# Segment scan: value projections of two pairs of heads in one matmul, and fewer semaphore waits on TensorE

## The edit

Values of two neighbouring items (an even one and the next) are projected together. The even step takes token groups 0 and 1 of both, the odd step groups 2 and 3, so each step has two matmuls of 256 columns in place of four of 128. ScalarE's copy out of PSUM, one in each step, now takes two groups of two items. Its wait for the place in `uu` is that of the later item. Six waits of TensorE in a step of the pipeline are left out, each implied by another wait that stays; two of them remain in a few steps only (`yt_c` for the first pair of a segment, `mu` before the update in the last steps).

```diff
                     def values(p):
                         free_bank(pe, "v", p)
-                        col = 2048 + p % PAIRS * P
-                        for g in range(BG):
-                            ins = pe.matmul(ps[:, bank_of("v", p), g * P:(g + 1) * P], xT[:, p // PAIRS % 2, g * P:(g + 1) * P], V["wqkv"][:, col:col + P],
+                        first = p - p % 2
+                        col = 2048 + first % PAIRS * P
+                        two = ps[:, bank_of("v", p), :].rearrange("p (n g d) -> p n g d", n=2, g=2)
+                        for k in range(2):
+                            g = 2 * (p % 2) + k
+                            ins = pe.matmul(two[:, :, k], xT[:, p // PAIRS % 2, g * P:(g + 1) * P], V["wqkv"][:, col:col + 2 * P].rearrange("p (n d) -> p n d", n=2),
                                             start=True, stop=True)
                         ins.then_inc(G["vp"], 1)
...
                     def project_out(p):
                         wait(pe, "otc", p + 1)
-                        wait(pe, "yt_c", p // PAIRS)
                         h = p % PAIRS
+                        if h == 0:
+                            wait(pe, "yt_c", p // PAIRS)
...
                             wait(pe, "mu", 2 * min(s - 5, PT - 1) + 1)
-                            wait(pe, "sgk", p + 1)
                             recall(p, 1, "kr_s")
...
-                            wait(pe, "mu", 2 * min(s - 5, PT - 1) + 2)
                             wait(pe, "add_d", 2 * p + 2)
                             score(p)
...
                             wait(pe, "kd", min(s - 1, PT))
-                            wait(pe, "sgq", p + 1)
                             recall(p, 0, "qr_s")
...
                             wait(pe, "qd", min(s - 1, PT))
-                            wait(pe, "sx", min(s, PT))
-                            wait(pe, "mu", 2 * p)
+                            if s > PT + 1:
+                                wait(pe, "mu", 2 * p)
                             wait(pe, "ud", p + 1)
                             update(p)
...
                         if s < PT:
+                            first = s - s % 2
                             wait(act, "vp", s + 1)
-                            wait(act, "up", s - PAIRS + 1)
-                            act.copy(uu[:, s % PAIRS, :, :, 0:DH], ps[:, bank_of("v", s), :].rearrange("p (g h d) -> p g h d", h=2, d=DH)).then_inc(G["v_c"], 1)
+                            wait(act, "up", first + 2 - PAIRS)
+                            to = uu[:, first % PAIRS:first % PAIRS + 2, 2 * (s % 2):2 * (s % 2) + 2, :, 0:DH].rearrange("p n g h d -> p n (g h) d")
+                            act.copy(to, ps[:, bank_of("v", s), :].rearrange("p (n c d) -> p n c d", n=2, d=DH)).then_inc(G["v_c"], 1)
```

## The program it belongs to

```python
def step(carry, inp):
    mem, z = carry
    q_s, k_s, v_s, qn_s, kn_s = inp
    scores = jnp.einsum('bhnd,bhmd->bhnm', q_s, k_s) * SCALE
    scores = jnp.where(mask, scores, -jnp.inf)
    sdpa = jnp.einsum('bhnm,bhmd->bhnd', jax.nn.softmax(scores, axis=-1), v_s)
    sq = elu1(qn_s)
    num = jnp.einsum('bhnk,bhkv->bhnv', sq, mem)
    den = jnp.einsum('bhnk,bhk->bhn', sq, z)[..., None]
    out = beta * (num / (den + 1e-06)) + (1.0 - beta) * sdpa
    sk = elu1(kn_s)
    prev_v = jnp.einsum('bhnk,bhkv->bhnv', sk, mem) / jnp.einsum('bhnk,bhk->bhn', sk, z)[..., None]
    mem = mem + jnp.einsum('bhnk,bhnv->bhkv', sk, v_s - prev_v)
    z = z + sk.sum(axis=2)
    return ((mem, z), out)
```

## Baseline

| What | Value |
|---|---|
| median of 3 runs | 3109.3 us (3105.91 to 3112.54) |
| profiled execution: time, span | 3109.39 us, 3107.6 us |
| busy over the span: TensorE, its weight loads | 2664.5 us (86%), 1513.6 us (49%) |
| busy over the span: VectorE, ScalarE, GpSimd | 2506.4 us (81%), 1875.9 us (60%), 1758.7 us (57%) |
| mean granted clock of TensorE | 0.936 |

### Profiler output for the unedited kernel

One profiled execution on the slowest core, in us unless ns is written; L12 is line 12 of the kernel. 1 busy time (PEld: TensorE's weight loads), 2 busy tenths in 40 slices (PEclk: granted clock), 3 DMA queues, 4 the chain that ended last, 5 costly groups with the idle time before them and its releaser, 6 DMA issues. The chain is left out here.

```text
span 3107.6 us, 129631 instructions
## 1 busy us (share of the span) xinstructions
PE 2664.5 (86%) x53553; PEld 1513.6 (49%) x53553; DVE 2506.4 (81%) x7598; ACT 1875.9 (60%) x3797; POOL 1758.7 (57%) x1988
## 2 busy tenths in 40 slices
PE   5887999999999999782331899999999998999998
PEld 2442333333333333372220666666666666666665
DVE  4677989999999999586606888888888888888887
ACT  5785999999999999630001555555455555555543
POOL 5883222222222222240063888888888888888886
PEclk9896999999999999895655999999999999999999
DMA  4676434444444443191023000000000000000000
GB/s 126 205 241 155 90 89 94 94 107 94 91 94 98 96 94 87 39 325 55 10 40 91 4 11 11 11 11 4 11 11 11 11 11 11 11 11 5 11 8 11
DMA packets 173633, 201.58 MB, mean 65 GB/s; under 512 B 31152, under 2 KB 134512, under 8 KB 172784
## 3 DMA queue, kind: packets, MB, share of 16 engines
q1 hardware_dynamic: 170480, 191.87, 23.8%
q0 software_dynamic: 2560, 1.35, 0.4%
HBM read 125.10 MB, written 67.24 MB: 62 GB/s over the span
## 5 line engine op out<-in xcount | busy, mean ns | idle before, releaser
L851 ACT ACTIVATE at_pA<-at_ps 128x512 f32<-128x512 f32 x1024 | 551.8, 614 | 57.8 <-DVE at_ps L903 51.1
L912 DVE CUSTOM_DVE_ANT_0 at_junk<-at_ps,w_cmask 128x512 f32<-128x512 f32 (+3 forms) x1024 | 463.4, 485 | 102.7 <-PE at_ps L754 95.4
L903 DVE TENSOR_TENSOR at_ps<-at_ps,w_ratio 128x128 f32<-128x128 f32 (+3 forms) x1024 | 451.2, 491 | 2.1 <-PE at_ps L748 0.5
L720 POOL TENSOR_SCALAR_AFFINE_SELECT at_pB<-at_pB 128x128 f32<-128x128 f32 x256 | 74.8, 292 | 640.4 <-ACT at_pB L857 638.3
L857 ACT ACTIVATE at_pB<-at_ps 128x512 f32<-128x512 f32 (+1 forms) x768 | 379.5, 531 | 53.0 <-PE at_ps L761 47.7
L2001 POOL TENSOR_TENSOR sc_rb<-sc_rb,v_sin 128x512 f32<-128x512 f32 x256 | 326.0, 1274 | 42.4 <-DVE sc_ra L2241 41.1
L2037 PE MATMUL sc_ps<-sc_xT,v_wqkv 128*128 128x512 f32 x512 | 287.2, 644 | 4.0 <-PEq L56 1.4
L748 PE MATMUL at_ps<-at_aq,at_ak 72*128 72x512 bf16 x1024 | 278.3, 388 | 0.2
L2200 ACT COPY sc_skN<-sc_ps 128x512 f32<-128x512 f32 x128 | 75.1, 587 | 324.8 <-PE sc_ps L2089 324.8
L1996 POOL TENSOR_TENSOR sc_sk<-sc_ee,sc_relu 128x512 f32<-128x512 f32 x128 | 165.4, 1293 | 180.8 <-ACT sc_ee L2191 180.7
L761 PE MATMUL at_ps<-at_bq,at_bk 75*128 75x512 bf16 (+3 forms) x1024 | 265.8, 302 | 1.5 <-ACT at_pB L857 0.9
(11 more groups left out here) (317 smaller groups left out, 5949.9 us busy)
## 6 DMA issues: line engine op xcount, KB each, us to landing
parts_scratch<-fr_parts SPq DMA_DIRECT2D x64, 384.0 KB, 4.1
at_bk<-parts_scratch SPq DMA_DIRECT2D x192, 96.0 KB
at_ak<-parts_scratch SPq DMA_DIRECT2D x192, 96.0 KB
v_scratch<-fr_v SPq DMA_DIRECT2D x32, 352.0 KB, 4.4
at_v<-v_scratch SPq DMA_DIRECT2D x32, 352.0 KB, 3.5
at_bq<-parts_scratch SPq DMA_DIRECT2D x128, 64.0 KB
at_aq<-parts_scratch SPq DMA_DIRECT2D x128, 64.0 KB
on_scratch<-at_on SPq DMA_DIRECT2D x32, 256.0 KB, 2.2
```

Of the source, the lines that this page charges most:

```text
L851: act.activation(pA[:, n % A_RING, j * S:(j + 1) * S], src, ACT.Exp).then_inc(exped, 1)
L903: dve.tensor_tensor(src[:, 0:wide], src[:, 0:wide], W["ratio"][:, S - wide:S], ALU.mult).then_inc(tilted, 1)
L912: ins = dve.tensor_tensor_reduce(junk[:, P * j * (j + 1) // 2:P * (j + 1) * (j + 2) // 2], src[:, col:col + wide], W["cmask"][:, S - wide: ...
```

## Forecast, written ahead of the run

TensorE was taken to bound the scan; values 4 to 5 us, waits 4 us and "issue" stalls 1 us, less perhaps 1 us where VectorE bounds, summed to about 9 to 10 us: 3099 us, range 3082 to 3109.

## Measured

About level: a run takes 0.31% less time than it did.

| Kernel | Median, us | Runs | Ratio to the kernel before, 95% interval |
|---|---|---|---|
| before | 3109.24 | 8 (3105.8 to 3113.57) | 1 |
| after | 3098.86 | 8 (3095.78 to 3106.04) | 0.9969 [0.9958, 0.9981] |

The change made the kernel faster by about 10 us, 0.3%. The profiled execution of after took 3102.11 us, with a span of 3100.2 us.

A forecast was written before the change was run, and what follows sets the result against it.

The forecast's parts named there:

- The bound: In the scan TensorE bounds, so its savings reach the end, less perhaps 1 us where VectorE bounds.
- The values: Projection of the values: four records of 256 columns for eight of 128 save 0.03 to 0.04 us a step, 4 to 5 us.
- The waits: Six TensorE waits left out a step: two counted as exposed, 0.03 us a step, 4 us in all.
- The "issue" stops: TensorE's idle time put down to "issue", mostly inside recall groups: fewer instructions shorten its 35.1 us by a few per cent, 1 us.
- The sum: Whole kernel: about 9 to 10 us saved, nearly all in steps that TensorE bounds, giving 3099 us.
- The other side: In the scan VectorE takes over the steps and the waits were all hidden: only about 2 us saved, 3107 us.
- the other rival: At TensorE's left-out waits: each costs 50 ns, so 38 us would be saved; no chance of its own given.

## Review

### Why the sum came out and three of its terms did not

**The main cause.** TensorE's queue in the scan is so dense with short matmuls that it waits for its own instructions. They come in blocks of 256, and in no trace did the first matmul of a block start sooner than 1.1 us after the transfer of the block had ended. In the kernel before TensorE stood still for 76.2 us of the 1410.3 us of the scan at these block boundaries, 61 us of it in the recalls and the scores. The change took about 13 of some 701 instructions out of a step, 6 blocks out of 350, and these stops fell to 65.1 us in one execution of the kernel after and 55.5 us in another. The shorter streaming of the values gave 2 to 3 us more, and about 10 us went back as longer waits of TensorE for VectorE (27.2 us before, 37.7 and 39.8 us after). The account for the first execution: -11.1 - 3.2 + 10.5 = -3.8 us, where its scan was 6.6 us shorter; for the second: -20.7 - 2.2 + 12.6 = -10.3 us, where it was 12.6 us shorter. The 2 to 3 us that are left in each are not traced to anything.

**The bound.** That TensorE bounds the scan and what it saves reaches the end held, but not as fully as was forecast: 1 us was set aside for VectorE, and it took back about 10 us.

**The values.** Forecast were 0.03 to 0.04 us a step, 4 to 5 us, from comparing eight records of 128 columns (1.09 us) with two records of 512 (1.05 us). Four records of 256 took 1.06 us, and over the scan the stretch from the values to the key recall fell from 138.3 to 135.1 us: 3.2 us. The mechanism was right and the size nearly so; what was missed is that the part also takes 8 instructions out of a step. With the values alone changed the kernel was faster by 0.33% [0.20%, 0.46%], 10 us, three times the streaming.

**The waits.** Forecast were 4 us, from two exposed waits a step at 15 to 17 ns, the pace of the small matmuls. This step failed: no stretch between the starts of two groups got shorter by a wait that went. From the query recall to the output projection, where one wait went, it is 0.79 us before and after; from the output projection to the transposes of the heads 0.96 us, and from there to the update 0.53 us, both unchanged too. With the waits left out alone the stretches to the key recall (1.09 us), the scores (0.49 us) and the query recall (1.06 us) kept their lengths as well. The slot of 15 to 17 ns was read off 53 matmuls of a recall in 0.79 us, but all 64 start in that time, 12 ns each. The price was off as well: with 16 wait instructions put ahead of the output projection, they followed each other at 106 ns, and the first 0.19 us of their 1.70 us were hidden behind the recall. One or two waits thus cost nothing at their place. Left out alone, the waits still gained 0.26% [0.15%, 0.37%], 8 us, and stops fell from 76.2 to 61.8 us.

**The "issue" stops.** Forecast was 1 us, "a few per cent" of 35.1 us in the recall groups, on the ground that fewer instructions shorten them. The direction was right and the term mis-sized: 11 to 21 us, and not in the recalls alone. Over the scan theirs stood at 39.0 us before and at 39.9 and 33.2 us in the two executions of after, those of the scores at 19.4 us and then at 12.2 and 11.4 us. An estimate could have been had from the trace before: if the scan ran all through at the pace of its instruction blocks, each of the 6 blocks saved would be worth 1410.3 / 350 = 4 us, 24 us together. It is no bound: with the waits left out alone 2.4 blocks were saved, 10 us by this estimate, and stops fell by 14 us in the one execution profiled.

**The sum.** Forecast were 9 to 10 us, and 3099 us; measured were 10.4 us, and 3098.86 us. That the sum came out is luck: the instruction stops, put far too low, and VectorE's share, put far too low too, cancelled in part, and an imagined gain at the waits stood in for the rest.

**The other side.** That VectorE would take over the steps, and only 2 us come through, did not happen, though TensorE's waits for it grew by 10 us. Nor did the other rival, 50 ns for each wait left out and 38 us in all: left out alone they gained 8 us.

**What speaks for the mechanism, and what stays open.** The stops inside a group lie at block boundaries in every kernel profiled, and one transfer of instructions stands ahead of each block. Where TensorE was held up elsewhere they shrank, with more blocks to fetch, not fewer: to 11.7 us with 16 extra wait instructions a step ahead of the output projection, to 26.1 us with the values in matmuls of 64 columns. So a stop is what the fetch of a block needs beyond the time that the queue takes for 256 instructions, and by that fewer instructions for the same work should shorten it; no run changed their number alone. Open is the share of each part: the values alone gave 10 us, the waits alone 8 us, both together 10 and 11.5 us on two chips, and intervals of 4 us to either side don't tell whether they add up. Nor was it parted whether leaving out a wait shortens the stops by the instruction that it saves or by the 106 ns that it holds the queue. And stops differed by 9.6 us between two executions of the same kernel, so their fall from one execution of the kernel before, 11 to 21 us, is known only roughly; the gain of some 10 us in the times is clear of noise.

### What to carry to other kernels

Where a queue works through many short instructions, "issue" stops in the middle of a group are to be counted against the position in the queue: if they lie a fixed number of instructions apart, instructions that take no time where they stand, redundant waits included, can still cost at the next block. Merge small matmuls and leave out implied waits in such stretches, and size the gain roughly by the blocks saved times the time of a block (here 24 us, of which 10 us came through). A saving on one engine is also to be charged with the wait for the next, here VectorE, which took about as much as three times the streaming gain.

### What the runs showed of the hardware

- TensorE stands still at a 256th instruction of its queue mostly where the 256 ahead ran fast: in some 3.3 us (median of the blocks that end in a stop, the stop left out) against 4.0 us where there is none. It was 76.2 us in 350 blocks, 122 of them with a stop of over 0.15 us. Matmuls here count twice, with their weight loads, and a float32 matmul with a full 128 x 128 stationary operand has two of each.
- The transfer of a block takes 1.06 us (median) and starts some 1.2 us after the first matmul of the block before; the first matmul of its own block starts at least 1.18 us after its end (the kernel before).
- Wait instructions of TensorE that follow each other start 106 ns apart, though their record shows 51 ns; a single one is hidden behind what is queued ahead of it; of 16 (1.70 us) 0.19 us were hidden behind short matmuls and 1.26 us behind the values.
- Records of 64 columns with a full set of weights start 112 ns apart inside their group, no faster than those of 128 columns (112 ns).
